# Seeded biases, logit differences and a mean-free decoder in a fused recurrent and expert block

## The diff under test

- The bias matmuls of both decodes and of the output projection are gone; ScalarE copies the biases (one row for all partitions) into the PSUM bank, and the matmuls add to it. For the controller and the router, one matmul with a row of ones seeds 256 columns.
- The router's weights become the 64 differences of two experts' columns, with an identity beside them, so that one matmul for each tile gives all differences and the controller's output. VectorE ranks the experts from the differences.
- The encoder's and the second sigmoid become tanh(x/2), with the factors and shifts folded into the weights and biases at the start; the router's becomes a tanh too. Both silus are one ScalarE instruction each and no longer a sigmoid and a multiply on GpSimd.
- The decoder's weights and bias lose their mean over the columns at the start. The norm then needs only the sum of squares, which ScalarE takes; VectorE's statistics go.
- The norm in front takes both inverse roots in one power.
- Experts are issued two fills up and two down at a time, with four buffers of hidden values. Slots move.

```diff
@@ slots at which each engine takes up its side work @@
-POOL_GATE_MUL = -3
-POOL_DEC_SILU = (38, 40)
-ACT_GATE_SIG = -4
+ACT_GATE_SILU = -5.5
-ACT_LOGITS_COPY = 6.5
-ACT_ROUTE_SIG = 9.5
+ACT_ROUTE_SIG = 8.0
-ACT_DEC_SIG = (35.5, 39)
+ACT_DEC_SILU = (35.5, 39.0)
+ACT_DEC_SQUARE = (29.0, 31.5)
+ACT_PROJ_MOMENTS = -25.5
+ACT_OUT_SEED = 37
+ACT_DEC_SEED = (24.5, 25.5)
-PE_PROJ_TRANSPOSE = (-22, -21)
-PE_PROJ_IN = (-20, -18)
+PE_PROJ_TRANSPOSE = (-23, -22)
+PE_PROJ_IN = (-21, -19)
-PE_CONTROLLER = 6
+PE_CONTROLLER = 5
-PE_CONTET = (17, 17, 18, 18)
+PE_CONTET = (15, 15, 16, 16)
-PE_EXPERTS = (19, 19, 19, 19, 19, 19, 19, 19, 19, 19, 19, 20, 22, 22, 24, 28, 28)
+PE_EXPERTS = (19, 19, 19, 19, 19, 20, 22, 24, 28)
-PE_TO_SPIKES = (31, 31, 31, 31)
-PE_DECODE = (33, 33)
-PE_FIN_TRANSPOSE = 39
+PE_TO_SPIKES = (30, 30, 30, 30)
+PE_DECODE = (32, 34)
+PE_FIN_TRANSPOSE = 40
-DVE_ROUTE = (7.25, 7.5, 7.75, 7.75, 8, 8.25, 9, 9.75)
+DVE_ROUTE = (7.5, 7.75, 8.0, 8.25, 8.25, 8.5)
-DVE_DEC_STATS = (28.75, 31.75)
-DVE_DEC_CENTRE = (30.75, 36.75)
-DVE_DEC_NORM = (32.75, 37.75)
+DVE_DEC_SCALE = (30.75, 36.75)
+DVE_DEC_SHIFT = (32.5, 37.75)
-DVE_DEC_AGGR = (29.75, 33.75)
...
+        hidden = [hT[:, 0, :], hT[:, 1, :], conte_flat[:, 0:2 * T2], conte_flat[:, 2 * T2:4 * T2]]
...
+        routed = ps_acc[:, T2:T2 + 2 * (E * E + M)].rearrange("p (q n) -> p q n", q=2)
+        lead = [routed[:, q, 0:E * E].rearrange("p (e j) -> p e j", e=E) for q in range(2)]
+        cont_acc = routed[:, :, E * E:E * E + M]
+
+        rank = ps_acc[:, 0:16].rearrange("p (q e) -> p q e", q=2)
+        weight = ps_acc[:, 16:32].rearrange("p (q e) -> p q e", q=2)
...
+                pool.wait_ge(p_moments, blk + 1)
+                pool.tensor_tensor(p_root[:, :, :], p_var[:, :, :], minus_half[:, :].rearrange("p (n q) -> p n q", n=2),
+                                   ALU.pow).then_inc(p_scale_steps, 1)
+                pool.wait_ge(p_scale_steps, 4 * blk + 1)
+                pool.tensor_tensor(p_nm[:, :], p_mean[:, :], p_root[:, 0, :], ALU.mult).then_inc(p_scale_steps, 1)
+                pool.tensor_tensor(p_rr[:, :], p_var[:, 0, :], p_root[:, 0, :], ALU.mult).then_inc(p_scale_steps, 1)
+                pool.wait_ge(p_scale_steps, 4 * blk + 3)
+                pool.tensor_tensor(p_rr[:, :], p_rr[:, :], p_root[:, 1, :], ALU.mult).then_inc(p_scale_steps, 1)
...
-            def dec_silu(blk, q):
-                pool.wait_ge(g_sigmoid, 2 * blk + q + 1)
-                pool.tensor_tensor(g[:, q, :], g[:, q, :], sg[:, :], ALU.mult).then_inc(sg_used, 1)
...
+            def proj_moments(blk):
+
+                act.wait_ge(p_stats_done, 4 * blk + 4)
+                act.activation(p_var[:, 0, :], p_mv[:, :, 1], ACT.Identity, bias=ln_eps[:, :])
+                act.activation(p_var[:, 1, :], p_mv[:, :, 1], ACT.Identity, bias=both_eps[:, :], scale=1.0 + RMS_EPS)
+                act.activation(p_mean[:, :], p_mv[:, :, 0], ACT.Copy, scale=-1.0).then_inc(p_moments, 1)
...
-            def gate_sig(blk, par):
+            def gate_silu(blk, par):
                 wait_drained(act, proj_fill(blk, FILL_WIN + 1))
-                if not is_first(blk):
-                    act.wait_ge(sg_used, sg_number(blk, None))
-                act.activation(sg[:, :], gt[:, par, :], ACT.Sigmoid).then_inc(gate_sigmoid, 1)
-
-            def sigmoids(src, k, bias):
+                act.activation(gt[:, par, :], gt[:, par, :], ACT.Silu).then_inc(gate_opened, 1)
+
+            def half_tanhs(src, k, bias):
                 for half in range(2):
                     m = 2 * k + half
                     ins = act.activation(wide[:, m, :], src[:, T2 * half:T2 * half + T2],
-                                         ACT.Sigmoid, bias=bias[:, m:m + 1])
+                                         ACT.Tanh, bias=bias[:, m:m + 1], scale=0.5)
...
-            def logits_copy(blk):
-                act.wait_ge(logits_ready, blk + 1)
-                act.activation(logit[:, :, :], logit_acc, ACT.Copy).then_inc(logits_copied, 1)
-
             def route_sig(blk):
-                act.wait_ge(route_steps, 8 * blk + 8)
-                act.activation(weight, margin, ACT.Sigmoid).then_inc(weight_ready, 1)
+                act.wait_ge(route_steps, 6 * blk + 6)
+                act.activation(weight, behind[:, :, :], ACT.Tanh, scale=-1.0).then_inc(weight_ready, 1)
...
-                drained(act.activation(hT[:, n % 2, :], bank[n % 2][:, :], ACT.Relu), at)
+                drained(act.activation(hidden[n % 4], bank[n % 2][:, :], ACT.Relu), at)
             def eo_copy(blk):
                 act.wait_ge(eo_ready, blk + 1)
                 act.activation(eoT, eo_acc, ACT.Copy).then_inc(eo_copied, 1)
-            def dec_sig(blk, q):
+            def dec_seed(blk, q):
+
+                if q == 0:
+                    wait_drained(act, (blk, C2S_FILL[1]))
+                else:
+                    act.wait_ge(acc_drained, 2 * blk + 1)
+                act.activation(dec_out[q][:, :], b_dec_all[:, :], ACT.Copy).then_inc(dec_seeded, 1)
+
+            def out_seed(blk):
+
+                wait_free(act, fin_fill(blk, FILL_FIN + 1))
+                act.activation(bank[1][:, :], b_out_all[:, :], ACT.Copy).then_inc(out_seeded, 1)
+
+            def dec_square(blk, q):
+                wait_dec_filled(act, blk, q)
+                if not (is_first(blk) and q == 0):
+                    act.wait_ge(d_stats_done, 2 * blk + q)
+                act.activation(squares[:, :], dec_out[q][:, :], ACT.Square,
+                               accum_out=d_ss[:, q:q + 1]).then_inc(d_stats_done, 1)
+
+            def dec_silu(blk, q):
                 wait_dec_drained(act, blk, q)
-                act.wait_ge(sg_used, sg_number(blk, q))
-                act.activation(sg[:, :], g[:, q, :], ACT.Sigmoid).then_inc(g_sigmoid, 1)
+                act.activation(g[:, q, :], g[:, q, :], ACT.Silu).then_inc(g_silu, 1)
...
+            act.wait_ge(weights_shaped, 1)
+            act.activation(w_dec_shift[:, :], w_dec_sum[:, :], ACT.Copy, scale=-0.5 / D).then_inc(weights_shaped, 1)
+            act.activation(w_s2c[:, :, :], w_s2c[:, :, :], ACT.Copy, scale=0.5)
+            act.activation(b_enc_col[:, :], b_enc_col[:, :], ACT.Copy, scale=0.5)
+            act.activation(b_c2s_col[:, :], b_c2s_col[:, :], ACT.Copy, scale=0.5)
+            act.activation(ln_g_all[:, :], ln_g_all[:, :], ACT.Copy, scale=D ** 0.5)
+            act.wait_ge(weights_shaped, 2)
+            for k in range(KH):
+                ins = act.activation(w_dec[:, k, :], w_dec[:, k, :], ACT.Identity, bias=w_dec_shift[:, k:k + 1], scale=0.5)
+            ins.then_inc(weights_shaped, 1)
+            gate_silu(0, 0)
+            act.wait_ge(columns_summed, 1)
+            act.activation(cont_bias[0:M, :], ps_acc[0:M, 8:9], ACT.Identity, bias=cont_bias[0:M, :]).then_inc(biases_shifted, 1)
...
+                pe.matmul(ps_acc[:, T2:T2 + 2 * (E * E + M)], ones[96:97, :], br_row, start=True, stop=True)
                 for k in range(KH):
                     half = k % 2
                     ins = pe.matmul(contT_acc[M * half:M * half + M, :], w_s2c[:, k, :], wide[:, k, :],
-                                    start=(k < 2), stop=(k >= KH - 2))
+                                    start=False, stop=(k >= KH - 2), skip_group_check=True)
...
-                    pe.matmul(logit_acc[:, q, :], ones[64:65, :], bias_rows[64:65, 0:E], start=True, stop=False)
-                    pe.matmul(logit_acc[:, q, :], tokens, w_r[:, :], start=False, stop=True)
-                    ins = pe.matmul(cont_acc[:, q, :], tokens, ident_2[:, :], start=True, stop=True)
+                    ins = pe.matmul(routed[:, q, :], tokens, w_r[:, :], start=False, stop=True,
+                                    skip_group_check=True)
...
-            def experts(blk, n):
-
-                if n < 16:
-                    expert_up(blk, n)
-                if n > 0:
-                    expert_down(blk, n - 1)
+            def experts(blk, p):
+
+                if p < 8:
+                    expert_up(blk, 2 * p)
+                    expert_up(blk, 2 * p + 1)
+                if p > 0:
+                    expert_down(blk, 2 * p - 2)
+                    expert_down(blk, 2 * p - 1)
...
+                pe.wait_ge(dec_seeded, 2 * blk + q + 1)
                 dst = dec_out[q]
-                pe.matmul(dst[:, :], ones[0:1, :], bias_rows[0:1, :], start=True, stop=False)
...
-                pe.matmul(bank[1][:, :], ones[32:33, :], bias_rows[32:33, :], start=True, stop=False)
+                pe.wait_ge(out_seeded, blk + 1)
...
-                    dve.wait_ge(logits_copied, blk + 1)
+                    dve.wait_ge(logits_ready, blk + 1)
                     for q in range(2):
-                        dve.tensor_tensor(atleast[:, q], others[:, q], own[:, q], ALU.is_ge)
-                        ins = dve.tensor_tensor(over[:, q], others[:, q], own[:, q], ALU.is_gt)
```

(106 more changed lines are left out.)

193 lines of the change are left out of this document (78 added, 115 removed).

## What the kernel has to compute

```python
xn = layernorm(x)
# recurrent branch, every second token
x_sub = xn[:, ::2]
x_sub = x_sub * rsqrt(mean(x_sub ** 2) + 1e-6) * g_norm
x_proj, gate = split(x_sub @ w_in.T + b_in)
h = tanh(h * A + xt[:, :, None] * Bm)      # 512 x 64 states, 2048 steps, one after another
y = h @ Cm.sum(0) + Dv * xt
s = repeat((y * silu(gate)) @ w_out.T + b_out, 2)
# expert branch, every token
cont = sigmoid(xn @ W_enc + b_enc) @ W_s2c + b_s2c
probs = softmax(cont @ Wr + br)            # 8 experts, the top 2 are kept and normalised
expert_out = sum over e of gate_e * (relu(cont @ W1[e] + b1[e]) @ W2[e] + b2[e])
dec = sigmoid(expert_out @ W_c2s + b_c2s) @ W_dec + b_dec
out = x + s * silu(layernorm(dec) * ln_g + ln_b)
```

## Where the time went without the edit

| | before |
|---|---|
| median of 3 runs | 6344.98 us (6344.37 to 6348.86) |
| profiled execution | 6343.27 us, span 6341.6 us |
| TensorE matmul busy | 6147.9 us (97%) |
| VectorE busy | 5732.7 us (90%) |
| GpSimd busy | 5613.0 us (89%) |
| ScalarE busy | 3988.1 us (63%) |
| mean granted TensorE clock | 0.988 |

### Its profile

The page is one execution under the profiler, slowest core; times in us unless marked ns, Lnnn a source line. Parts: engine busy times, 40 slices in busy tenths (PEclk is TensorE's granted clock), DMA queues, the critical chain, the costliest instruction groups (busy, mean ns, idle before and its releaser), DMA issues.

```text
span 6341.6 us, 89178 instructions
## 1 busy us (share of the span) xinstructions
PE 6147.9 (97%) x29376; PEld 3202.8 (51%) x29376; DVE 5732.7 (90%) x10060; ACT 3988.1 (63%) x8390; POOL 5613.0 (89%) x3276
## 2 busy tenths in 40 slices
PE   5999999999999999999999999999999999999998
PEld 3555545555555455455554554555545545555554
DVE  4999999999999999999999999999999999999997
ACT  3666666666666666666666666666666666666665
POOL 4988989989889889899898898998988989989987
PEclk9999999999999999999999999999999999999999
DMA  5444444444434444444344444443444444444443
GB/s 144 104 110 99 110 105 104 110 102 107 110 99 110 105 103 110 102 107 112 97 110 106 103 113 102 105 113 95 109 108 102 114 101 106 112 96 110 109 102 80
DMA packets 157799, 672.95 MB, mean 106 GB/s; under 512 B 45589, under 2 KB 46613, under 8 KB 91799
## 3 DMA queue, kind: packets, MB, share of 16 engines
q1 hardware_dynamic: 157336, 667.24, 42.5%
HBM read 616.73 MB, written 50.33 MB: 105 GB/s over the span
## 4 chain that ended last, share of the span: by engine, by line
PE 91%; DVE 3%; POOL 3%; ACT 1%; issue 1%; SPq 1%; DMA 0%; POOLq 0%; DVEq 0%
PE bank L844 17%; PE bank L793 14%; PE ps_y L760 14%; PE ps_acc L856 9%; PE ps_acc L899 7%; PE bank L899 7%; PE bank L780 7%; PE bank L920 3%; PE bank L878 3%; PE bank L832 2%; POOL u L498 1%; PE bank L891 1%; PE ps_acc L891 1%; PE ps_acc L805 1%; PE ps_acc L878 1%
## 5 line engine op out<-in xcount | busy, mean ns | idle before, releaser
L498 POOL TENSOR_TENSOR u<-xb,bt 128x1024 f32<-128x1024 f32 x2048 | 4831.7, 2367 | 535.2 <-DVE ps_z L996 521.3
L600 ACT ACTIVATE h<-ps_z 128x512 f32<-128x512 f32 x4096 | 2377.1, 602 | 1280.0 <-DVE ps_z L996 1208.3
L990 DVE TENSOR_TENSOR ps_z<-h,ps_A 128x512 f32<-128x512 f32 x4096 | 2673.9, 691 | 416.0 <-ACT h L600 369.5
L996 DVE TENSOR_TENSOR ps_z<-ps_z,u 128x512 f32<-128x512 f32 x4096 | 2660.6, 691 | 8.7 <-POOL u L498 8.7
L844 PE MATMUL bank<-wide,w 65*128 65x256 f32 x4096 | 1138.8, 403 | 7.6
L760 PE MATMUL ps_y<-h,c_wide 128*32 128x512 f32 x8192 | 986.5, 599 | 0.0
L844 PEld LDWEIGHTS bank<-wide,w 65*128 65x128 f32 x4096 | 698.9, 189 | 454.6 <-issue 320.2
L793 PE MATMUL bank<-xnT,w_enc 128*128 128x256 f32 x4096 | 920.9, 383 | 6.5 <-ACT wide L623 6.5
L793 PEld LDWEIGHTS bank<-xnT,w_enc 128*128 128x128 f32 x4096 | 769.7, 190 | 213.0 <-issue 106.1
L681 ACT ACTIVATE hT<-bank 128x512 f32<-128x512 f32 x1024 | 604.1, 598 | 384.0 <-PE bank L844 366.6
L856 PE MATMUL ps_acc<-hT,w 128*64 128x256 f32 x4096 | 668.0, 404 | 6.7
(11 more groups left out here) (107 smaller groups left out, 4295.7 us busy)
## 6 DMA issues: line engine op xcount, KB each, us to landing
xb<-x_proj_scratch SPq DMA_DIRECT2D x2048, 256.0 KB, 4.5
xbuf<-in_L_attn_x SPq DMA_DIRECT2D x256, 128.0 KB
xres<-in_L_attn_x SPq DMA_DIRECT2D x512, 64.0 KB
out<-g SPq DMA_DIRECT2D x256, 128.0 KB
x_proj_scratch<-xp SPq DMA_DIRECT2D x256, 64.0 KB
w_in<-in_L_attn_w_in SPq DMA_DIRECT2D x1, 2048.0 KB
w_enc<-in_L_ffn_W_enc SPq DMA_DIRECT2D x1, 2048.0 KB
w_dec<-in_L_ffn_W_dec SPq DMA_DIRECT2D x1, 2048.0 KB
```

Source lines behind the costliest of these rows:

```text
L498: pool.tensor_tensor(u[:, tau % 2, :, :], xt, bt[:, :, :], ALU.mult).then_inc(u_ready, 1)
L600: act.activation(h[:, tau % RING, f, :], ps_z[:, f, :], ACT.Tanh).then_inc(h_ready, 1)
L990: dve.tensor_tensor(ps_z[:, f, :], h[:, (tau - 1) % RING, f, :], ps_A[:, f, :], ALU.mult).then_inc(m_done, 1)
L996: dve.tensor_tensor(ps_z[:, f, :], ps_z[:, f, :], u[:, tau % 2, f, :], ALU.add).then_inc(z_ready, 1)
```

## On the chip

The edit saved 3.2% of the run time.

The changed kernel takes 6141.2 us (median of 4 runs, 6128.35 to 6170.54), against 6346.64 us before: a ratio of 0.9683, 95% interval 0.9648 to 0.9718, so 205 us or 3.2 us for each of the 64 blocks. The prediction was 6085 us, with 6040 to 6150 us as the range: the time lies near the upper end of the range, and the gain is 205 us where 260 us were forecast.

The account below looks back on a forecast made before the run. TensorE, busy 97% of the span, was taken as the bound; 3.85 us plus most of 0.60 us, less 0.5 us, gave about 4.0 us a block, 256 us; with a 6 us longer start, 6085 us, range 6040 to 6150.

Parts of the forecast that it names:

- The bias matmuls: Both decodes and the output projection: 1.05 us for each of three matmuls, 3.15 us a block off TensorE's chain.
- The router: Router matmuls on TensorE: 1.8 us a block before, about 1.1 us after including the seed, so 0.7 us saved.
- The pairing: Experts phase: four hidden buffers instead of two should hide most of the 0.60 us wait for the last relu.
- The new waits: 0.5 us a block taken off the gain, as routed inputs are transposed four times in a row without y matmuls between.
- The sum: All terms net: about 4.0 us a block, 256 us in all, start about 6 us longer, giving 6085 us.
- Off the chain and only make room: GpSimd loses three multiplies of 1.3 us a block, VectorE about 2.7 us of statistics and routing; these only make room.
- VectorE as the next bound: VectorE, 90% busy, would be about 93% busy plus waits at a 93 us block; part of the gain may be lost.
- The 416 us: Time that VectorE's recurrence was said to have waited for ScalarE's tanh in the kernel before.
- Silu and tanh share a table: ScalarE in the recurrence: if they do not share, three silus a block cost two 1283 ns loads each, 7.7 us.
- The 6480 us: Approximate kernel time if silu and tanh do not share an activation table; chance of a slower kernel overall 0.08.
- The start: Before the blocks: about 6 us longer through the sums over the decoder's weights.

## Afterwards

### Why the prediction was right in direction and 56 us too low

**The main cause of the gain.** TensorE set the end before, with 91% of the chain that ended last, and its busy time became shorter by 367 us: the three bias matmuls of a block went to ScalarE, the router became shorter, and the experts were issued two up and two down. The span became shorter by 204 us; the other 163 us turned into idle time of TensorE. That it kept as much rests on VectorE and GpSimd, which the same change relieved and which give TensorE its banks back. With the bias matmuls put back the changed kernel takes 6231.2 us, with single fills for the experts (and ScalarE's copy of the gates early enough) 6233.1 us, against 6141.2 us: some 90 us for each, of a gain of 205 us, each measured with the rest of the change in place. Neither stands by itself. On the kernel before, taking the bias matmuls off TensorE alone made it 40 us slower (6385.5 us) and the pairing alone 170 us slower (6513.5 us). What the other parts, that is the router, the norm in front and the new places of the slots, bring was not tried one by one; the change without the pairing (6233.1 us) is no faster than the kernel before with the bias matmuls gone and the work of GpSimd and VectorE cut (6223.9 us).

**The bias matmuls: the price on TensorE right, the gain not.** The prediction took 3.15 us a block, 202 us. They bring 90 us. TensorE comes to the controller earlier and waits 1.33 us there for VectorE to free ps_acc, 84 us in all; with the bias matmuls back this wait is gone. Over all waits TensorE is idle for 66 us more without the bias matmuls, and its busy time is only 150 us shorter instead of 202 us, with a mean granted clock of 0.986 against 0.993.

**The router: mis-sized.** The prediction counted 0.7 us a block, with 0.45 us for the seed of 256 columns and about 0.32 us for each half. At the full clock the seed takes about 0.60 us and the two halves 0.71 us together, so some 0.5 us of the former 1.8 us are saved.

**The pairing: its gain not seen.** The prediction counted only the wait for the last relu, "most of" 0.60 us. That wait was small to begin with: in the trace before, TensorE needs 3075.32 - 3073.98 = 1.34 us for the last two fills down, where two take 2 x 0.58 = 1.16 us, so it lost about 0.2 us; the rest of the relu's 0.60 us ran beside a fill down. What the prediction missed is that a pair of fills up and down takes 3.28 us one by one and 2.94 us with two up and two down. By itself that is some 2.7 us a block, 174 us; it brings 92 us, since TensorE ran at a mean granted clock of 0.986 with the pairs and 0.998 without them. That part made up for much of what the other terms lost, so that the time within the range is in part luck.

**The new waits: mis-sized.** The prediction allowed 0.5 us a block. TensorE's idle time rose by 163 us, 2.5 us a block, chiefly the 1.33 us ahead of the controller and 1.45 us ahead of the second half of the input projection, less a shorter wait for VectorE ahead of the transposes.

**The sum does not give the forecast.** 4.0 us a block are 256 us, and 6345 - 256 + 6 us for the longer start is 6095 us; the prediction says 6085 us. By its own terms it was 46 us too low and not 56.

**"Off the chain and only make room" was wrong as a judgement of worth.** The prediction so judged the work taken off GpSimd (its multiplies) and VectorE (statistics and routing). With GpSimd's multiplies and VectorE's decoder statistics cut to 8 of 512 columns, and nothing else changed, the kernel takes 6320.7 us, 24 us less. But without that relief the kernel before becomes 40 us slower when its bias matmuls go to ScalarE (6385.5 us), and with it 120 us faster (6223.9 us). TensorE was then at its banks before VectorE and GpSimd had freed them: it waited 2.40 us for VectorE's last multiply, which waited for GpSimd's multiply of the silu. The relief is what lets TensorE keep the time that the lost bias matmuls free. A sign of this stood in the trace before: the prediction had read one block of the chain, and in the next one it leaves TensorE from 3116.91 to 3129.93 us and runs through this multiply of GpSimd (the second of these rows: start us, us, what) to VectorE's last two multiplies:

```profile
3124.82 2.34 POOL u L498
3127.16 1.24 POOL g L544
...
3129.18 0.61 DVE g L1098
```

VectorE's busy time fell by 5732.7 - 5633.6 = 99 us, 1.5 us a block, where 2.7 us were forecast; ScalarE's rose by 221 us, 3.5 us a block, as forecast.

**VectorE as the next bound: right, and it came sooner than allowed for.** VectorE is 92% busy after, and VectorE and ScalarE hold 49% of the chain. With another 226 us taken off TensorE's decode the kernel took 6161.0 us, no faster than the 6141.2 us of the change. With VectorE's scaling of the two decoder tiles cut to 8 of 512 columns it took 6113.0 us. The 416 us that the prediction puts down to the tanh are all the idle time before that multiply; 369.5 us of them ended with a tanh.

**Silu and tanh share a table: the likeliest case held.** There are two loads of 1283 ns in the whole run, the second at 73.79 us. The Trainium skill, in "ScalarE activation tables: per-element evaluation and per-set limits", section "What a function is on this engine", puts two functions in different sets one such load apart and says that two in one set need no switch; the trace has no load in the 64 blocks of tanh and silu in turn. The 6480 us given for the other case do not follow from its 7.7 us a block: 6085 + 7.7 x 64 is 6578 us.

**The start: about 2 us, not 6.** The first chunk of the projected inputs is fetched at 77.85 us instead of 75.88 us.

### What to carry to other kernels

When the bounding engine is 97% busy and the next ones are at 90%, price a cut of its work together with the instants at which the others free its buffers: it keeps only what they can follow. Test such a cut alone and with the relief of the others: here the bias matmuls off TensorE gave +40 us alone, the lighter work for GpSimd and VectorE -24 us alone, and the two -120 us together. And where TensorE's order or another engine's order of small copies changes, look at every wait on TensorE and at the granted clock before the sum of the durations, since one wait of 1.9 us in each block, in a bad place, cost 1138 us in all.

### What the runs showed of the hardware that was not expected

- The order of matmuls matters at equal work and clock: fills of 65 rows up and of 64 columns down, one by one, take 1.64 us for one of each; two up and two down take 2.94 us, 1.47 us for one of each. Why the alternation costs 0.17 us was not separated.
- What a wait costs through the granted clock is not in a sum of durations. With single fills TensorE waited 1.88 us in each block for a small copy and then ran its fills at 0.50 of the full clock, 1.2 GHz, in the stretches from 3084 to 3112 us; the mean clock of the run was 0.849 and the time 7371.2 us. With the copy earlier the mean was 0.998 and the time 6233.1 us. The Trainium skill, in "TensorE: Matmul & The Clock Gate", section "Part 1: The HAM clock gate", has a monitor set the clock by how busy TensorE has been recently; this pair of runs agrees in direction.
- The low clock also came where TensorE had hardly waited. In the kernel before it was at 0.50 from 3028 to 3030 us after ten microseconds in which TensorE was busy throughout. With the pairing alone on the kernel before, some blocks of 97 us ran at a mean clock of 0.98 and others at 0.84 or 0.82, with the same instructions. With VectorE's scaling of the decoder tiles cut, the clock was at 0.51 for 28 us of fills without a gap. Such long stretches without a long wait stand only in traces of kernels with paired fills, and none in those of the kernel before and of the change with single fills and the early copy. What starts them stays open.
